# Transposed activations by transposing DMAs in place of TensorE transposes and a ScalarE copy

## The chip, the cores and the metric

The kernel runs on the 8 cores of one Trainium2 chip. Each core computes two of the sixteen sequences by itself; nothing passes between cores. The metric is the device time in microseconds of the slowest core, from its first to its last instruction and the little around it.

## The reference

One transformer layer on x of shape 16 x 2048 x 1024, float32: a layer norm, linear attention and a tree-routed feed-forward layer, both fed by the same normalised rows, and their sum added to x.

```python
xn = _layernorm(x, axis=-1)
x = x + _L0_attn_ref(xn, ...) + _L0_ffn_ref(xn, ...)
...
q = split_heads(x @ Wq.T + bq); k = split_heads(x @ Wk.T + bk); v = split_heads(x @ Wv.T + bv)
q = _feature_map(q); k = _feature_map(k)          # x + 1 above 0, else exp(x)
kv = einsum('bhnd,bhnm->bhdm', k, v)
out = einsum('bhnd,bhdm->bhnm', q, kv) / maximum(einsum('bhnd,bhd->bhn', q, k.sum(2)), EPS)
return out @ Wo.T + bo
...
logits = x @ W_in.T + b_in                        # 8 trees of 255 nodes
decisions = logits > 0; acts = silu(logits)
return (acts * nodes_on_the_decided_path) @ W_out.T
```

## The kernel before

A core has two sequences, called batches in the code, of 16 tiles of 128 rows each. Matmuls take bfloat16 operands and contract over the 1024 features, so they need xn transposed, features on the partitions: `s_xnt[g]` holds that for a group g of four tiles, as 8 blocks of 128 features by 512 rows.

For each batch, the first stage ("stage A" below; the loop over t in lines 539 to 550) goes over the 16 tiles. For tile t TensorE is given, in this order: `stage_k(t)` (16 matmuls, line 276), `stage_kv(t - 1)` (16 small matmuls that add up K^T V of all heads in one PSUM slot, line 324), `transpose_xn(t + 1)` (8 transposes against an identity into a PSUM slot, line 249), and `stage_v(t)` (16 matmuls, line 300). ScalarE copies the transposes from PSUM to `s_xnt` (line 254). `stage_phik(t)` makes the feature map of K: DVE adds the bias (line 285), ScalarE takes exp (line 288), DVE joins the two (line 290). `stage_vcopy(t)` copies V on ScalarE (line 309). Then `ln(t + 2)` normalises a tile that lies two ahead: statistics on DVE (lines 224 to 227), the reciprocal deviation on ScalarE (lines 229 and 232), and xn in bfloat16 on DVE (line 234), into one of two buffers `s_xn[k]`, k = t mod 2. Each engine works off its own queue in this program order, and waits on semaphores.

Then four groups of four tiles each pass through three further stages, which read `s_xnt[g]`: the query projection with its normaliser (line 387 on), the tree logits (line 437) with path selection (line 466), and the output (lines 487 and 498) with the residual add (line 507). The product of K^T V with Wo is formed once per batch, in place of Wo, so Wo is loaded anew for the second batch (line 627).

DMAs have two issuers. POOL issues the weights at the start (lines 193 and 198), 20 MB read as float32 and written as bfloat16. SP issues everything else in program order: loads of x (`load_x`, line 160; three buffers `s_x`, used first for the layer norm and, reloaded, for the residual) and stores of y (line 510). `next_load(s)` issues the load that lies three ahead in the order of use, as soon as its buffer is free: after the `ln` that read it, or after its y store has landed. At the end of batch 0 (`nxt`, lines 618 to 636) the first two tiles of batch 1 are normalised among the last two output tiles, and the first is transposed there (line 629).

The bookkeeping is by hand: `em.sig` makes an instruction raise a semaphore and returns the event, `em.wait` makes an engine wait for one. `xn_ev[t]` is the event that xn of tile t stands, `xn_free[k]` that its buffer may be overwritten, `xnt_ev[t]` that its part of `s_xnt` stands; `stage_k(t)` and `q_pair` wait for the latter.

Of the kernel before, what the change touches and what calls it, by code (L numbers as in the profile page):

```python
# [15 lines left out]
TPB = 16  # L16
# [63 lines left out]
def build_nc():  # L80
# [22 lines left out]
    def sb(name, cols, dt):  # L103
        return nc.alloc_sbuf_tensor(name, [128, cols], dt).ap()
# [7 lines left out]
    s_xnt = [sb(f"s_xnt{g}", 4096, BF16) for g in range(NG)]  # L112
# [3 lines left out]
    s_xn = [sb(f"s_xn{i}", D, BF16) for i in range(2)]  # L116
    s_dec = [sb(f"s_dec{i}", 512, BF16) for i in range(2)]
    s_ident = sb("s_ident", 128, BF16)
# [23 lines left out]
    em = Em(nc)  # L142
    names = ["sc", "sbk", "sbv", "swq", "swo", "swin", "swout", "st", "sv", "ss"]
    names += [f"sx{i}" for i in range(3)] + [f"so{i}" for i in range(3)]
    names += [f"swk{c}" for c in range(8)] + [f"swv{c}" for c in range(8)]
    for s in names:
        em.sem(s)
    T, V, S, Y, G = (em.eng[e] for e in "TVSYG")

    pp = [nc.alloc_psum_tensor(f"p{i}", [128, 1024], F32).ap() for i in range(4)]  # L150
    ppb = [p.bitcast(BF16) for p in pp]
# [5 lines left out]
    def load_x(s, t):  # L157
        i = s % 3
        em.wait("Y", x_free[i])
        d = Y.dma_start(out=s_x[i], in_=x_d[128 * t:128 * (t + 1), :])  # L160
        x_at[s] = (i, em.sig(d, f"sx{i}", 16))

    def seq_a(t):
        return t + (TPB if t >= TPB else 0)

    def seq_b(t):
        return t + (TPB if t < TPB else 2 * TPB)

    load_x(0, 0)
    for dst, src in ((s_ident, ident_d), (s_path, path_d), (s_thr, thr_d),  # L170
                     (s_bcol, bcol_d)):
        i = Y.dma_start(out=dst, in_=src)
        ev_c = em.sig(i, "sc", 16)
# [9 lines left out]
    for a in range(2):  # L183
        i = Y.dma_start(out=s_bv[64 * a:64 * a + 64, :],
                        in_=bass.AP(tensor=bv_d.tensor, offset=bv_d.offset + 512 * a,
                                    ap=[[0, 64], [1, 512]]))
# [4 lines left out]
    for s_w, w_d, nm, evs in ((s_wk, wk_d, "swk", ev_wk), (s_wv, wv_d, "swv", ev_wv)):  # L191
        for c in range(8):
            i = G.dma_start(out=s_w[:, 1024 * c:1024 * (c + 1)],
                            in_=w_d[128 * c:128 * (c + 1), :])
# [14 lines left out]
    i = V.memset(s_cns[:, 2:3], -1.0)  # L209
    ev_cns = em.sig(i, "sv")  # L210
    em.wait("V", ev_c)
    i = V.tensor_scalar(s_bq1, s_bcol[:, 0:8], 1.0, None, ALU.add)
# [5 lines left out]
    xn_ev = {}  # L218
# [21 lines left out]
    slot_free = [None] * 4  # L240
    xnt_ev = {}

    def transpose_xn(t, slot, half):
        k = t % 2
        g, q = (t % TPB) // 4, t % 4
        em.wait("T", xn_ev[t], slot_free[slot], ev_c)
        pb = ppb[slot][:, 1024 * half:1024 * (half + 1)]
        for c in range(8):
            i = T.transpose(pb[:, 128 * c:128 * (c + 1)],  # L249
                            s_xn[k][:, 128 * c:128 * (c + 1)], s_ident)  # L250
        e = em.sig(i, "st")
        xn_free[k] = e
        em.wait("S", e)
        i = S.copy(s_xnt[g].rearrange("p (c j) -> p c j", c=8)[:, :, 128 * q:128 * (q + 1)],  # L254
                   pb.rearrange("p (c j) -> p c j", c=8))
        e = em.sig(i, "ss")
        slot_free[slot] = e
        xnt_ev[t] = e

    def s_vh(k):  # L260
        return s_v[k].rearrange("p (h j) -> p h j", h=NH)
# [107 lines left out]
    def take():  # L369
        s = ring[0] % 4  # L370
        ring[0] += 1
        return s
# [140 lines left out]
    def next_load(s):  # L513

        n = s + 3
        if n >= 4 * TPB:
            return
        b, r = n // (2 * TPB), n % (2 * TPB)
        load_x(n, b * TPB + r % TPB)
# [2 lines left out]
    m_ev = [None] * 8  # L522
    ln(0)
    next_load(0)
    transpose_xn(0, 2, 0)
    ln(1)
    next_load(1)
    ev_o3 = None
    ev_attn = None
    for b in range(NB):  # L530
        t0 = b * TPB

        em.wait("V", ev_bk)
        e = em.sig(V.tensor_scalar(s_bk1, s_bk1, 1.0, None, ALU.add), "sv")
        ev_bk1 = e
        em.wait("V", ev_o3)
        V.memset(s_vh(0)[:, :, 64:65], 1.0)
        ev_ones = em.sig(V.memset(s_vh(1)[:, :, 64:65], 1.0), "sv")
        for t in range(t0, t0 + TPB):
            ev_k = stage_k(t)  # L540
            if t > t0:
                stage_kv(t - 1, ev_ones)
            if t + 1 < t0 + TPB:
                transpose_xn(t + 1, 2, (t + 1) % 2)
            ev_v = stage_v(t)
            ev_pk = stage_phik(t, ev_k, ev_bk1)
            kv_in[t] = (ev_pk, stage_vcopy(t, ev_v))
            if t + 2 < t0 + TPB:
                ln(t + 2)
                next_load(seq_a(t + 2))  # L550

        ring[0] = 0
        for g in range(NG):
            G_ = b * NG + g
            last_g = g == NG - 1
            q_pair(G_, 0)
            if g == 0:
                stage_kv(t0 + TPB - 1, ev_ones)
                ev_kb, ev_bd = stage_bd(b)
            q_pair(G_, 1)  # L560
            n0 = n_mm(0, ev_kb)
            n_mul(0, n_act(0, *n0))
            q_pair(G_, 2)
            n1 = n_mm(1, ev_kb)
            n_mul(1, n_act(1, *n1))
            q_pair(G_, 3)
            if g == 0:
                s = take()
                em.wait("T", slot_free[s], ev_bd)
                for j in range(8):  # L570
                    i = T.transpose(ppb[s][:, 128 * j:128 * (j + 1)],
                                    s_bd[:, 128 * j:128 * (j + 1)], s_ident)
                e = em.sig(i, "st")
                em.wait("V", e)
                ev_bdt = em.sig(V.tensor_copy(s_bdt, ppb[s][:, 0:1024]), "sv")
                slot_free[s] = ev_bdt
            n2 = n_mm(2, ev_kb)
            n_mul(2, n_act(2, *n2))
            L = {0: l_mm(G_, 0)}
            n3 = n_mm(3, ev_kb)  # L580
            ev3 = n_act(3, *n3)
            mask_ev = [None] * 8
            dec = {}
            silu = {}
            ev_bdt_use = None
            for p in range(8):
                if p > 0:
                    L[p] = l_mm(G_, p)
                    cs, ce = c_mm(p - 1, dec[p - 1])
                if g == 0:  # L590

                    s = take()
                    em.wait("T", slot_free[s], ev_bdt, ev_wo)
                    for half in range(2):
                        i = T.matmul(pp[s][:, 512 * half:512 * (half + 1)],
                                     s_bdt[:, 128 * p:128 * (p + 1)],
                                     s_wo[:, 1024 * p + 512 * half:1024 * p + 512 * (half + 1)],
                                     start=True, stop=True)
                    ev_bdt_use = em.sig(i, "st")
                if g == 0 or 2 <= p <= 5:  # L600
                    em.wait("V", ev_bdt_use)
                    V.memset(s_msk[96:128, 1024 * p:1024 * p + 512], 1.0 if p == 0 else 0.0)
                dec[p] = l_dec(p, *L[p])
                if p == 0:
                    n_mul(3, ev3)
                    S.preload_act_table_set(SET_SILU)
                silu[p] = l_silu(p, *L[p], dec[p], rn_free[1])
                if p > 0:
                    mask_ev[p - 1] = c_mask(p - 1, cs, ce, silu[p - 1])
                if g == 0:  # L610
                    em.wait("S", ev_bdt_use)
                    m_ev[p] = em.sig(S.copy(s_wo[:, 1024 * p:1024 * (p + 1)], pp[s]), "ss")  # L612
                    slot_free[s] = m_ev[p]
            if not (last_g and b == NB - 1):
                S.preload_act_table_set(SET_LN)
            for i_ in range(4):
                t = t0 + 4 * g + i_
                nxt = last_g and b + 1 < NB
                s = take()
                ev_attn = o_attn(i_, s)  # L620
                if i_ == 0:
                    cs, ce = c_mm(7, dec[7])
                    mask_ev[7] = c_mask(7, cs, ce, silu[7])
                if nxt and i_ == 3:
                    ev_bk = load_bk(ev_attn)
                    em.wait("G", ev_attn)
                    ev_wo = load_w(s_wo, wo_d, "swo", 8, D)
                    ts = take()
                    transpose_xn(t0 + TPB, ts, 0)
                ev_o3 = o_ffn(i_, s, mask_ev)  # L630
                if nxt and i_ >= 2:
                    ln(t0 + TPB + i_ - 2)
                o_add(t, s, ev_o3)
                next_load(seq_b(t))
                if nxt and i_ >= 2:
                    next_load(seq_a(t0 + TPB + i_ - 2))
    em.wait("Y", *[(f"so{i}", em.cnt[f"so{i}"]) for i in range(3)])
    return nc

# [42 lines left out]
```

How the kernel before makes its waits and increments, by code:

```python
    def wait(self, e, *evs):  # L64
        for ev in evs:
            if ev is None:
                continue
            s, v = ev
            if v <= self.seen[e][s]:
                continue
            self.eng[e].wait_ge(self.sems[s], v)
            self.seen[e][s] = v
# [1 line left out]
    def sig(self, inst, s, k=1):  # L74
        self.cnt[s] += k
        inst.then_inc(self.sems[s], k)
        return (s, self.cnt[s])
```

## Time and profile before

| | |
|---|---|
| median of 3 runs | 1048.99 us (1048.43 to 1049.04) |
| profiled execution | 1049.5 us, span 1048.5 us on its slowest core |
| spans of the 8 cores | 1043.8 to 1048.5 us |
| TensorE busy | 982.1 us, 94% of the span |
| DVE busy | 461.6 us, 44% |
| ScalarE busy | 341.3 us, 33% |
| moved by DMA | 71.47 MB |

Busy time is counted from the start to the end of each instruction. Matmuls are pipelined, so the mean duration of one (379 ns for 512 columns) is longer than the distance from one to the next; for what a matmul costs in a run of them, take the distance of the starts. The granted clock is TensorE's, as a share of 2.4 GHz; its mean over the execution is 0.984 on the slowest core.

### The profile page before, as it was taken

The page shows a single profiled execution, that of the slowest core. Times are in us where ns is not written, and L with a number is a line of the kernel's source. Part 1 is how long each engine was busy: PE and PEld are TensorE (multiplying, and loading weights), DVE is VectorE, ACT ScalarE, POOL GpSimd, SP SyncE. Part 2 cuts the span into 40 slices and gives each one's busy share as a digit, 9 for nine tenths or more (in the row PEclk, how much of TensorE's full clock was granted, in tenths as well). Part 3 has the DMA queues.
Part 4 walks back from the last instruction along what each step waited for, and adds up shares of the span by engine and source line. Part 5 has one row for each costly group of instructions (what it writes and reads, how often), then busy time and mean ns, then how long its engine had stood idle before and what let it go on. Part 6 is the DMA issues. An engine that isn't in the chain of part 4 may idle for free.

```text
span 1048.5 us, 13091 instructions; the slowest of 8 cores (1043.8 to 1048.5 us)
## 1 busy us (share of the span) xinstructions
PE 982.1 (94%) x5104; PEld 447.8 (43%) x5104; DVE 461.6 (44%) x652; ACT 341.3 (33%) x448; POOL 13.5 (1%) x25
## 2 busy tenths in 40 slices
PE   1699998999999999999969999989999999999998
PEld 0244443444444444444424444434444444444443
DVE  2256655641561263065125566465136306514621
ACT  1144443630540262063004444455125206303410
POOL 4000000000000000000000000000000000000000
PEclk9899998999999999999989999989999999999999
DMA  9999930003101200210273222100220031022011
GB/s 184 182 196 207 194 97 1 1 1 104 57 1 62 100 1 21 101 40 2 80 164 100 79 61 65 36 1 1 65 97 1 21 100 41 1 81 81 1 41 61
DMA packets 23436, 71.47 MB, mean 68 GB/s; under 512 B 2384, under 2 KB 2512, under 8 KB 23376
## 3 DMA queue, kind: packets, MB, share of 16 engines
q1 hardware_dynamic: 14848, 51.76, 15.1%
q0 software_dynamic: 8528, 18.88, 11.6%
q8 instruction: 42, 0.69, 0.3%
q14 instruction: 18, 0.15, 0.0%
HBM read 72.73 MB, written 16.78 MB: 85 GB/s over the span
## 4 chain that ended last, share of the span: by engine, by line
PE 85%; DMA 6%; DVE 3%; ACT 3%; issue 1%; POOL 1%; ACTq 0%; DVEq 0%; SPq 0%; POOLq 0%
PE p L498 20%; PE p L437 19%; PE p L387 11%; PE p L300 10%; PE p L276 10%; PE p L487 9%; DMA s_wv<-wvt 3%; PE p L466 2%; DMA s_x<-x 2%; PE p L249 1%; PE p L407 1%; DMA y<-s_x 1%; PE p L324 1%; DVE s_phi L425 1%; ACT s_msk L416 1%
## 5 line engine op out<-in xcount | busy, mean ns | idle before, releaser
L437 PE MATMUL p<-s_xnt,s_win 128*128 128x512 bf16 x1024 | 231.4, 379 | 8.2 <-ACT s_msk L457 8.2
L498 PE MATMUL p<-s_wout,s_msk 128*128 128x512 bf16 x1024 | 226.2, 379 | 0.0
L437 PEld LDWEIGHTS p<-s_xnt,s_win 128*128 128x128 bf16 x1024 | 99.8, 98 | 130.4 <-issue 11.5
L498 PEld LDWEIGHTS p<-s_wout,s_msk 128*128 128x128 bf16 x1024 | 100.2, 98 | 120.6
L507 DVE TENSOR_TENSOR s_x<-p,s_x 128x1024 f32<-128x1024 f32 x32 | 39.2, 1224 | 245.0 <-PE p L498 245.0
L276 PE MATMUL p<-s_wk,s_xnt 128*128 128x512 bf16 x512 | 122.4, 393 | 17.7 <-DVE s_x L507 10.1
L392 ACT ACTIVATE s_phi<-p,s_bcol 128x512 bf16<-128x512 f32 x64 | 43.7, 683 | 289.0 <-PE p L387 289.0
L300 PE MATMUL p<-s_wv,s_xnt 128*128 128x512 bf16 x512 | 119.4, 385 | 7.1 <-DMA s_wv<-wvt 7.1
L387 PE MATMUL p<-s_xnt,s_wq 128*128 128x512 bf16 x512 | 119.6, 390 | 1.3 <-DVE s_msk L360 1.3
L476 DVE SCALAR_TENSOR_TENSOR s_msk<-p,s_thr,s_msk 128x512 bf16<-128x512 f32 x128 | 90.1, 745 | 69.4 <-PE p L466 64.5
L487 PE MATMUL p<-s_wo,s_phi 128*128 128x512 bf16 x512 | 116.0, 379 | 1.7 <-ACT s_wo L612 1.7
L276 PEld LDWEIGHTS p<-s_wk,s_xnt 128*128 128x128 bf16 x512 | 51.2, 100 | 84.2 <-issue 28.0
L454 ACT ACTIVATE s_msk<-p,s_bcol 127x512 bf16<-127x512 f32 x64 | 44.0, 687 | 116.9 <-DVE s_dec L448 115.9
L387 PEld LDWEIGHTS p<-s_xnt,s_wq 128*128 128x128 bf16 x512 | 50.9, 100 | 66.4 <-issue 9.7
L487 PEld LDWEIGHTS p<-s_wo,s_phi 128*128 128x128 bf16 x512 | 50.0, 98 | 62.6 <-issue 2.7
L300 PEld LDWEIGHTS p<-s_wv,s_xnt 128*128 128x128 bf16 x512 | 49.0, 99 | 63.0 <-issue 11.7
L290 DVE SCALAR_TENSOR_TENSOR s_msk<-s_phi,s_msk 128x1024 bf16<-128x1024 bf16 x32 | 39.2, 1226 | 57.4 <-ACT s_phi L288 57.4
L254 ACT COPY s_xnt<-p 128x1024 bf16<-128x1024 bf16 x32 | 32.4, 1012 | 92.3 <-PE p L249 92.3
L285 DVE TENSOR_TENSOR s_msk<-p,s_phi 128x1024 f32<-128x1024 f32 x32 | 39.2, 1224 | 32.5 <-PE p L276 32.4
L425 DVE SCALAR_TENSOR_TENSOR s_phi<-s_msk,s_phi 128x1024 bf16<-128x1024 f32 x32 | 39.2, 1225 | 27.9 <-ACT s_msk L419 27.9
L396 DVE SCALAR_TENSOR_TENSOR s_phi<-p,s_bq,s_phi 128x512 bf16<-128x512 f32 x64 | 48.1, 751 | 6.8 <-DVE s_phi L394 0.2
L309 ACT CAST s_msk<-p 128x1024 bf16<-128x1024 f32 x32 | 32.4, 1012 | 55.0 <-PE p L300 55.0
(52 smaller groups left out, 545.0 us busy)
## 6 DMA issues: line engine op xcount, KB each, us to landing
s_x<-x SPq DMA_DIRECT2D x64, 512.0 KB, 3.8
y<-s_x SPq DMA_DIRECT2D x32, 512.0 KB, 2.7
s_wo<-wot POOLq DMA_DIRECT2D x2, 2048.0 KB, 35.5
s_win<-wint POOLq DMA_DIRECT2D x1, 4096.0 KB, 92.5
s_wout<-woutt POOLq DMA_DIRECT2D x1, 4096.0 KB, 124.8
s_wk<-wkt POOLq DMA_DIRECT2D x8, 256.0 KB, 15.2
s_wv<-wvt POOLq DMA_DIRECT2D x8, 256.0 KB, 29.6
s_wq<-wqt POOLq DMA_DIRECT2D x1, 2048.0 KB, 61.6
```

The source lines that it names most:

```text
L276: i = T.matmul(pp[0][:, 512 * half:512 * (half + 1)], s_xnt[g][:, 512 * c + 128 * q:512 * c + 128 * (q + 1)], s_wk[:, 1024 * c + 512 * hal ...
L285: e = em.sig(V.tensor_tensor(s_kf, pp[0], s_bk1, ALU.add), "sv")
L300: i = T.matmul(pp[1][:, 512 * half:512 * (half + 1)], s_xnt[g][:, 512 * c + 128 * q:512 * c + 128 * (q + 1)], s_wv[:, 1024 * c + 512 * hal ...
L387: i = T.matmul(pt, s_wq[:, 1024 * c + 128 * j:1024 * c + 128 * (j + 1)], s_xnt[g][:, 512 * c:512 * (c + 1)], start=(c == 0), stop=(c == 7))
L392: e = em.sig(S.activation(ph, pt, AF.Exp, bias=s_bcol[:, j:j + 1]), "ss")
L396: e = em.sig(V.scalar_tensor_tensor(ph, pt, s_bq1[:, j:j + 1], ph, ALU.add, ALU.max), "sv")
L425: e = em.sig(V.scalar_tensor_tensor(ph, rn, 1.0 / EPS_AT, ph, ALU.min, ALU.mult), "sv")
L437: i = T.matmul(pp[s][:, 512 * ab:512 * (ab + 1)], s_win[:, 2048 * c + c0:2048 * c + c0 + 128], s_xnt[g][:, 512 * c:512 * (c + 1)], start=( ...
L454: e = em.sig(S.activation(s_msk[0:127, 1024 * p:1024 * p + 512], pp[s][0:127, 0:512], AF.Silu, bias=s_bcol[0:127, 8 + 2 * p:9 + 2 * p]), "ss")
L476: e = em.sig(V.scalar_tensor_tensor(m, pp[s][:, 512 * ab:512 * (ab + 1)], s_thr[:, ab:ab + 1], m, ALU.is_ge, ALU.mult), "sv")
L487: i = T.matmul(pp[s][:, 512 * half:512 * (half + 1)], s_phi[:, 512 * j + 128 * i_:512 * j + 128 * (i_ + 1)], s_wo[:, 1024 * j + 512 * half ...
L498: i = T.matmul(pp[s][:, 512 * half:512 * (half + 1)], s_msk[:, 512 * n + 128 * i_:512 * n + 128 * (i_ + 1)], s_wout[:, 1024 * n + 512 * ha ...
```

## The change

`transpose_xn(t)` no longer uses TensorE, PSUM and ScalarE. It has SP wait for `xn_ev[t]` and issue one DMA that reads the 128 x 1024 bfloat16 tile `s_xn[k]` and writes its transpose into the same place of `s_xnt[g]` as before: 8 blocks of 128 features by 128 rows. Two semaphores, one for each `s_xn` buffer, say that it has landed; that event is both `xn_free[k]` and `xnt_ev[t]`.

The calls move. Before, tile t + 1 was transposed in the iteration of tile t, between the small kv matmuls and V. After, tile t + 2 is handed to SP at the end of the iteration of tile t, right behind `ln(t + 2)` and the x load that `next_load` issues. Tiles 0 and 1 of the first batch, and 0 and 1 of the second, are handed over behind their `ln` and `next_load` too; the PSUM slot that was taken for the latter goes.

```diff
--- before.py
+++ after.py
@@ -142,6 +142,7 @@
     em = Em(nc)
     names = ["sc", "sbk", "sbv", "swq", "swo", "swin", "swout", "st", "sv", "ss"]
     names += [f"sx{i}" for i in range(3)] + [f"so{i}" for i in range(3)]
+    names += ["sxt0", "sxt1"]
     names += [f"swk{c}" for c in range(8)] + [f"swv{c}" for c in range(8)]
     for s in names:
         em.sem(s)
@@ -240,21 +241,15 @@
     slot_free = [None] * 4
     xnt_ev = {}
 
-    def transpose_xn(t, slot, half):
+    def transpose_xn(t):
         k = t % 2
         g, q = (t % TPB) // 4, t % 4
-        em.wait("T", xn_ev[t], slot_free[slot], ev_c)
-        pb = ppb[slot][:, 1024 * half:1024 * (half + 1)]
-        for c in range(8):
-            i = T.transpose(pb[:, 128 * c:128 * (c + 1)],
-                            s_xn[k][:, 128 * c:128 * (c + 1)], s_ident)
-        e = em.sig(i, "st")
+        em.wait("Y", xn_ev[t])
+        i = Y.dma_start_transpose(
+            out=s_xnt[g].rearrange("p (c j) -> p c j", c=8)[:, :, 128 * q:128 * (q + 1)],
+            in_=s_xn[k])
+        e = em.sig(i, f"sxt{k}", 16)
         xn_free[k] = e
-        em.wait("S", e)
-        i = S.copy(s_xnt[g].rearrange("p (c j) -> p c j", c=8)[:, :, 128 * q:128 * (q + 1)],
-                   pb.rearrange("p (c j) -> p c j", c=8))
-        e = em.sig(i, "ss")
-        slot_free[slot] = e
         xnt_ev[t] = e
 
     def s_vh(k):
@@ -522,9 +517,10 @@
     m_ev = [None] * 8
     ln(0)
     next_load(0)
-    transpose_xn(0, 2, 0)
+    transpose_xn(0)
     ln(1)
     next_load(1)
+    transpose_xn(1)
     ev_o3 = None
     ev_attn = None
     for b in range(NB):
@@ -540,14 +536,13 @@
             ev_k = stage_k(t)
             if t > t0:
                 stage_kv(t - 1, ev_ones)
-            if t + 1 < t0 + TPB:
-                transpose_xn(t + 1, 2, (t + 1) % 2)
             ev_v = stage_v(t)
             ev_pk = stage_phik(t, ev_k, ev_bk1)
             kv_in[t] = (ev_pk, stage_vcopy(t, ev_v))
             if t + 2 < t0 + TPB:
                 ln(t + 2)
                 next_load(seq_a(t + 2))
+                transpose_xn(t + 2)
 
         ring[0] = 0
         for g in range(NG):
@@ -625,8 +620,6 @@
                     ev_bk = load_bk(ev_attn)
                     em.wait("G", ev_attn)
                     ev_wo = load_w(s_wo, wo_d, "swo", 8, D)
-                    ts = take()
-                    transpose_xn(t0 + TPB, ts, 0)
                 ev_o3 = o_ffn(i_, s, mask_ev)
                 if nxt and i_ >= 2:
                     ln(t0 + TPB + i_ - 2)
@@ -634,6 +627,7 @@
                 next_load(seq_b(t))
                 if nxt and i_ >= 2:
                     next_load(seq_a(t0 + TPB + i_ - 2))
+                    transpose_xn(t0 + TPB + i_ - 2)
     em.wait("Y", *[(f"so{i}", em.cnt[f"so{i}"]) for i in range(3)])
     return nc
```

## Rows read from the trace of the kernel before

**Rows 1.** the chain that ended last by engine, share of the span (page)

```profile
PE 85%; DMA 6%; DVE 3%; ACT 3%; issue 1%; POOL 1%; ACTq 0%; DVEq 0%; SPq 0%; POOLq 0%
```

**Rows 2.** timeline, stage A: start, duration, engine, line, tiles [idle before]

```profile
55.26 3.62 PE L276 MATMUL p<-s_wk,s_xnt 128*128 128x512 bf16 x16
...
58.81 0.44 PE L324 MATMUL p<-s_msk 128*64 128x65 bf16 x16
58.98 1.22 DVE L285 TENSOR_TENSOR s_msk<-p,s_phi 128x1024 f32<-128x1024 f32 x1 [0.42 <-PE p L276]
...
59.18 0.62 PE L249 MATMUL p<-s_ident,s_xn 128*128 128x128 bf16 x8
...
59.64 3.62 PE L300 MATMUL p<-s_wv,s_xnt 128*128 128x512 bf16 x16
59.89 1.01 ACT L254 COPY s_xnt<-p 128x1024 bf16<-128x1024 bf16 x1 [2.25 <-PE p L249]
60.80 1.15 ACT L288 ACTIVATE s_phi<-s_msk,s_cns 128x1024 bf16<-128x1024 f32 x1
...
63.09 3.62 PE L276 MATMUL p<-s_wk,s_xnt 128*128 128x512 bf16 x16
63.20 0.69 DVE L224 BATCH_NORM_STATS2 s_st<-s_x 128x6 f32<-128x512 f32 x1
...
65.58 0.81 DVE L234 TENSOR_SCALAR s_xn<-s_x,s_mv,s_rs 128x1024 bf16<-128x1024 f32 x1 [0.79 <-ACT s_rs L232]
...
70.92 3.62 PE L276 MATMUL p<-s_wk,s_xnt 128*128 128x512 bf16 x16
```

**Rows 3.** DMA busy tenths in 40 slices of the span (page)

```profile
DMA  9999930003101200210273222100220031022011
```

**Rows 4.** the last weights: issue in the timeline, then size and landing

```profile
12.66 1.31 POOL L198 DMA_DIRECT2D s_wout<-woutt  x1
...
s_wout<-woutt POOLq DMA_DIRECT2D x1, 4096.0 KB, 124.8
```

**Rows 5.** DMA queues, 46 to 137 us (two rows), then 560 to 665 us

```profile
q0 software_dynamic: 4789, 11.78, 82.2%
q1 hardware_dynamic: 1584, 5.77, 19.8%
...
q1 hardware_dynamic: 2016, 7.34, 23.8%
```

**Rows 6.** groups: the transposes and the copy; busy us, mean ns | idle before

```profile
L249 PE MATMUL p<-s_ident,s_xn 128*128 128x128 bf16 x256 | 20.2, 223 | 17.0 <-DVE s_xn L234 17.0
...
L254 ACT COPY s_xnt<-p 128x1024 bf16<-128x1024 bf16 x32 | 32.4, 1012 | 92.3 <-PE p L249 92.3
```

**Rows 7.** x loads (line 160), 46 to 80 us, then 137 to 165 us

```profile
DMA to landing us min/median/max: 9.1/9.6/10.2
...
DMA to landing us min/median/max: 3.9/4.0/4.0
```

**Rows 8.** timeline: xn of tile 2

```profile
48.35 0.81 DVE L234 TENSOR_SCALAR s_xn<-s_x,s_mv,s_rs 128x1024 bf16<-128x1024 f32 x1 [10.90 <-ACT s_rs L232]
```

**Rows 9.** start of batch 1: x loads of 529.9 and 552.8; timeline

```profile
L160 SPq DMA_DIRECT2D s_x<-x x2: 327/376/424, 529.9 to 530.3; - x2
...
DMA to landing us min/median/max: 11.2/12.7/14.1
...
545.73 5.79 PE L276 MATMUL p<-s_wk,s_xnt 128*128 128x512 bf16 x16 [10.11 <-DVE s_x L507]
...
552.77 46.23 SPq L160 DMA_DIRECT2D s_x<-x  x8
...
DMA to landing us min/median/max: 3.9/4.3/4.7
...
555.26 3.62 PE L276 MATMUL p<-s_wk,s_xnt 128*128 128x512 bf16 x16
...
571.82 3.62 PE L276 MATMUL p<-s_wk,s_xnt 128*128 128x512 bf16 x16
```

**Rows 10.** a stretch: us, busy by engine, granted clock, DMA share, GB/s

```profile
545.73:548.50 2.77, 2.77 (x7) 0.99 (x8) 0.07 (x1) 0.00 (x0) 0.00 (x0) 0.50 1.07 201
```

## Prediction

> **What bounds the kernel now.** I read the chain of work that ended last first: 85% of it is TensorE and only 6% a DMA [rows 1], so an instruction taken off TensorE is worth its own time, and one that TensorE has to wait for costs its wait. The transposes sit in the stage that makes K, V and the running K^T V (16 tiles of 128 rows per batch, stage A here); the three later stages have none, so the timeline of stage A is next [rows 2]. K of tile 2 starts at 55.26, of tile 3 at 63.09, of tile 4 at 70.92: 7.83 us a tile, with K, the small kv matmuls, the eight transposes and V back to back and no idle TensorE between. The reader is to see a second thing there, a loop two tiles long. K of tile 2 ends at 58.81; DVE adds the bias, ScalarE takes the exponential, DVE finishes phi, and only then do the statistics of tile 4 begin (63.20), because `ln(t+2)` is behind `stage_phik(t)` on both queues. xn of tile 4 stands at 65.58 + 0.81 = 66.39, and its K starts at 70.92. Third view: DMA by slices and by queue. The DMA engines are full for the first eighth of the span [rows 3], by the weights: the last of them is issued at 12.66 and lands 124.8 us later, at 137.5 [rows 4]. Between 46 and 137 us the weight queue takes 82.2% and the x loads 19.8% of all engines [rows 5].
>
> **What is removed.** Eight transposes hold TensorE from 59.18 to 59.64, 0.46 us [rows 2]; there are 256 of them [rows 6], 32 tiles, of which 31 stand in a busy TensorE queue: 31 x 0.46 = 14.3 us at most. The ScalarE copy (32 x 1.012 us [rows 6]) is off the path but not quite free: it runs at 59.89 to 60.90, and the exponential that could start at about 60.3, when the bias add (58.98 + 1.22) is done, starts at 60.80 [rows 2]. Without it, xn comes 0.5 us earlier. The PSUM slot it used is waited for by nobody else here.
>
> **What is added.** One transposing DMA of 256 KB per tile, issued by SP. It adds no new place for SP to wait, since the x load ahead of it in SP's queue waits for the same xn. But that load is issued first, on the same queue, and takes the same engines; behind the transpose stand only x loads for tiles three ahead, and the y stores.
>
> Call D the time from the end of xn to the start of K that uses it. The loop is then K (55.26 to 58.81, 3.55 us) plus the way from there to xn (66.39 - 58.81 = 7.6, less 0.5, so 7.1 us) plus D, for two tiles. TensorE needs 2 x (7.83 - 0.46) = 14.74 us for two tiles. So D is covered up to 14.74 - 3.55 - 7.1 = 4.1 us, and each us above it is paid once per pair of tiles. Before, a pair takes 15.66, so the change breaks even at D = 5.0. Everything hangs on D, which the trace doesn't show.
>
> D with the weights gone: an x load of 512 KB takes 4.0 us from issue to landing [rows 7], and the transpose follows it. Lower end: its own 256 KB go at the rate of the x load's packets, half of 8 packets per engine x 0.198 us (23.8% of 105 us x 16 engines over 2016 packets [rows 5]), so 0.8 us and D = 4.8; if it did not queue behind the load at all, a transfer of that size could land below 4.1. Upper end: one packet of that price for every 256 bytes, 64 per engine, 12.7 us, D = 16.7. I take one packet per row of xn, as the x loads have one per row, 8 per engine, 1.6 us: D = 5.7, nearest to the loads of the same queue. No row excludes a gain.
>
> The Trainium skill, Advanced Engine Details and Errata, section X-Bar Transpose (TRN2), says that transposing DMAs are as fast as regular ones. No run here shows it yet; by that sentence D would be the lower end, 4.8, and the sum below about 1095.
>
> D under the weights: the x loads then land after 9.6 us [rows 7], 5.6 more for 8 packets, 0.7 us for each turn that the weight queue takes. Lower end 9.6 + 0.8 = 10.4; upper end 9.6 + 64 x 0.9 = 67; by the same choice 9.6 + 8 x 0.9, about 17, and if the delay goes by bytes rather than by packets about 13. I take 15.
>
> **The sum, batch 0.** xn of tile 2 is done at 49.16 [rows 8], so K of tile 2 starts at about 64 and not at 55.26. A pair then takes 3.55 + 7.1 + 15 = 25.7, and TensorE idles some 10 us of it in one piece. After an idle stretch of 10.1 us K took 5.79 us and not 3.62 [rows 2, 9], with the granted clock at 0.50, the 1.2 GHz level, in that stretch [rows 10]; 2.2 us more, inside the loop: 27.9 a pair. K of tile 4 is at 92, of tile 6 at 120, and tile 8's transpose is issued at about 133. The weights end at 137.5, so it lands by 137.5 + 5.7 = 143.2. Before, K of tile 8 started at 55.26 + 6 x 7.83 = 102.2: 41 us late. Whatever the start of the kernel loses (tile 0's transpose also queues among the weights) is swallowed there, because that point hangs on the weights' end. From there a pair takes 3.55 + 7.1 + 5.7 = 16.35, 0.7 more than before, three times, and one cold K 2.2: batch 0 is 45 us longer.
>
> **Batch 1.** Tile 16's transpose is issued near 530.7 behind two x loads that take 11.2 and 14.1 us [rows 9], the second landing at about 544.4; K of tile 16 starts at 545.73 for another reason and may be some us late. Tile 17's transpose stands in SP's queue behind a y store that has to land first: the loads ahead of it leave SP at 552.77 and land up to 4.7 us after issue [rows 9], so it lands at about 559.5, where K of tile 17 before started at 555.26. That also absorbs what K of tile 16 lost. This K is cold (+2.2). K of tile 19 follows at 559.5 + 5.75 + 7.1 + 5.7 = 578, against 571.82 [rows 9], 6 us late; six more pairs at 0.7 make it 10. The y stores and loads behind the transposes on SP have three tiles' time, 23 us; I cost them at nothing, and if that cover went, xn itself would be late by the excess.
>
> Sum: 45 + 10 = 55 on the profiled execution's 1049.5 (span 1048.5 and 1.0 around it); the median of the runs is 0.5 less. Forecast 1104.
>
> **Rivals.** (a) The transposes are hidden: the transfer doesn't queue behind the x load, or is served ahead of the other traffic, so that D stays below 4.1 also under the weights. It decides at D = 5.0 in both batches. For it: it is half an x load, and y stores land in less time than loads. Against: every transfer on SP's queue under the weights is slowed, and the x load is ahead in the same queue. Then 14.3 us are saved less some 2 at tile 17: 1037. With D near 5 without the weights and 6 with them it comes out within 2 us of 1049. (b) Small packets: each 256-byte piece is a packet of its own. D = 16.7 without the weights; a pair takes 10.65 + 16.7 + 2.2 = 29.6, 14 more than before. Batch 0: with D near 67 K of tile 2 is at 116, that of tile 4 lands only when the weights are gone, at about 154 and 83 us late, then five pairs, +70; batch 1 seven pairs, +98: 1300. Half that price per packet (D = 10.3) gives 7.5 a pair for seven pairs in batch 1, 52, and with the weights at 41 + 3 x 7.5 + 2, about 65 in batch 0: 1166. For it: a transpose writes other partitions than it reads, so a 2 KB row can't be written as it is read. Against: on the side that is read, the 8 rows of each engine are contiguous 2 KB.
>
> The Trainium skill speaks against the change here: VectorE: DVE Perf Modes, section The three transpose paths, gives 1309 ns for one 128x128 block by DMA against 390 ns by TensorE. The row has 219 ns for TensorE and 0.46 us for eight back to back [rows 2, 6]; eight DMA blocks in a row would be an estimated 10.5 us by that page, D near 14.5 and rival (b).
>
> **Chances.** The forecast's case (D of 4.8 to 8 without the weights, 10 or more with them) 64%; alone it spans 1075 to 1150. Rival (a) hidden 10%, its break-even edge 5%, rival (b) 21%, half of it below 1190. The range 1046 to 1190 leaves out (a) and the worse half of (b). A measurement of this kernel tells 0.2%, about 2 us, from no change: faster 0.10, same 0.05, slower 0.85.
>
> **What would show it.** In the timeline of stage A: no L249 or L254 rows; TensorE's wait for K named as a DMA into s_xnt; a pair of tiles near 28 us before 137 us and 16.4 after; K of 5.8 us after the long waits. In the DMA issues: about 5 to 6 us from a transpose's issue to landing in batch 1, some 15 under the weights. If K never waits for s_xnt, the forecast is wrong by its sign; if the transposes land after 9 us or more in batch 1, it is too low. It is also wrong if the transposes slow the x loads or weights enough to move the later stages.

## The result: 1120 us, 6.9% slower

The changed kernel takes 1120.4 us in the median where the kernel before takes 1049.0; the ratio of the times is 1.069, with a 95% interval of 1.063 to 1.075. The median is that of four executions (1116.5 to 1127.2 us); a fifth, in which the four cores of one die ran at a lower granted clock, took 1218.9 us and is left out. The profiled execution took 1116.6 us, with a span of 1115.6 us on its slowest core, 67.1 us longer than the span before. In what follows spans and starts are from profiled executions, each on its slowest core.

The chain of the changed kernel by engine, then its longest group of waits (engine, line, tile, what it waited for: total us, times, longest):

```profile
PE 68%; DMA 15%; DVE 7%; ACT 5%; issue 3%; SPq 1%; DVEq 0%; ACTq 0%
...
PE p L271 <- DMA s_xnt<-s_xn: 115.1, 18, 41.0
```

TensorE had 85% of the chain [rows 1] and has 68% now. DMAs went from 6% to 15%, and one wait, K for the transposed tile, holds 115.1 us (41.0 of them lie at the very start, where the kernel before also waited). The matmuls of the query projection mark where stage A ends in each batch; their first start, before and after (engine, line, count: durations, first and last start):

```profile
L387 PE MATMUL p<-s_xnt,s_wq x512: 379/379/631, 164.5 to 968.6; 128*128 128x512 bf16 x171
```

```profile
L382 PE MATMUL p<-s_xnt,s_wq x512: 379/379/631, 222.2 to 1036.0; 128*128 128x512 bf16 x171
```

Batch 0's stage A ends 57.8 us later (222.25 against 164.46). All that follows, batch 1's stage A included, adds the other 9.3 us (67.1 - 57.8). K in the timeline of the changed kernel (start, duration, engine, line [idle before]): tiles 0 to 4 of batch 0, with the transposing DMA that SP issues for tile 3 at 70.93; then tiles 8 to 10; then tiles 16, 17, 19 and 31 of batch 1:

```profile
40.95 5.35 PE L271 MATMUL p<-s_wk,s_xnt 128*128 128x512 bf16 x16 [40.95 <-DMA s_xnt<-s_xn]
58.06 5.33 PE L271 MATMUL p<-s_wk,s_xnt 128*128 128x512 bf16 x16 [8.30 <-DMA s_xnt<-s_xn]
...
70.93 7.28 SPq L248 DMA_TRANSPOSE s_xnt<-s_xn  x1
...
79.39 4.91 PE L271 MATMUL p<-s_wk,s_xnt 128*128 128x512 bf16 x16 [12.07 <-DMA s_xnt<-s_xn]
105.35 5.57 PE L271 MATMUL p<-s_wk,s_xnt 128*128 128x512 bf16 x16 [17.12 <-DMA s_xnt<-s_xn]
123.12 5.23 PE L271 MATMUL p<-s_wk,s_xnt 128*128 128x512 bf16 x16 [8.27 <-DMA s_xnt<-s_xn]
...
157.44 3.61 PE L271 MATMUL p<-s_wk,s_xnt 128*128 128x512 bf16 x16 [1.14 <-DMA s_xnt<-s_xn]
164.83 3.62 PE L271 MATMUL p<-s_wk,s_xnt 128*128 128x512 bf16 x16
173.54 3.61 PE L271 MATMUL p<-s_wk,s_xnt 128*128 128x512 bf16 x16 [1.17 <-DVE s_st L226]
...
608.85 6.40 PE L271 MATMUL p<-s_wk,s_xnt 128*128 128x512 bf16 x16 [16.02 <-DMA s_xnt<-s_xn]
618.54 3.62 PE L271 MATMUL p<-s_wk,s_xnt 128*128 128x512 bf16 x16
...
637.25 3.62 PE L271 MATMUL p<-s_wk,s_xnt 128*128 128x512 bf16 x16
...
733.01 3.61 PE L271 MATMUL p<-s_wk,s_xnt 128*128 128x512 bf16 x16 [0.32 <-DMA s_xnt<-s_xn]
```

While the weights load, K follows K after 17 to 26 us where it was 7.83 [rows 2], with waits of 8 to 17 us. With the weights gone, a pair of tiles takes 16.1 us in batch 0 (157.44 to 173.54) and 16.0 in the mean of batch 1 (six pairs from 637.25 to 733.01), where it was 15.66. From issue to landing the transposes take, from 46 to 124 us and then from 620 to 740 us (minimum, median, maximum):

```profile
DMA to landing us min/median/max: 11.6/28.1/34.2
...
DMA to landing us min/median/max: 4.3/4.5/5.2
```

The queues (packets, MB, share of 16 engines) show how the data goes. First SP's queue over the whole execution, of the kernel before and of the changed one; then both queues of the changed one from 46 to 120 us:

```profile
q1 hardware_dynamic: 14848, 51.76, 15.1%
...
q1 hardware_dynamic: 48640, 60.15, 19.2%
...
q0 software_dynamic: 4395, 11.00, 90.5%
q1 hardware_dynamic: 4331, 2.55, 17.9%
```

Before, SP's queue moved 14,848 packets in all. The 33,792 new ones are 1056 for each of 32 transposes, that is 1024 of 256 bytes and 32 more, 64 pieces per engine. And in the loaded stretch both queues moved almost the same number of packets, 4395 and 4331, although the weight queue's carry 2.5 KB each and the other's 0.6 KB in the mean: the counts are those of engines that take the queues turn by turn. One turn, a packet of each, is 74 us / (4395 / 16), 0.27 us. A tile needs 64 turns for its transpose and 8 for its x load: 72 x 0.27 = 19.4 us, and K of tiles 0 to 4 (40.95 to 123.12) is 20.5 us apart in the mean.

### The profile page after: what moved, and what is told of

The parts are those of the page before. It is cut to its first block, busy times and chain, and to the rows that moved or that the text cites. A ratio compares the mean times of both kernels' runs of the same rounds, so it can differ in the third digit from the quotient of the medians.

```text
span 1115.6 us, 12545 instructions; the slowest of 8 cores (1107.6 to 1115.6 us)
## 1 busy us (share of the span) xinstructions
PE 973.2 (87%) x4848; PEld 432.9 (39%) x4848; DVE 461.4 (41%) x652; ACT 312.3 (28%) x416; POOL 13.5 (1%) x25
## 3 DMA queue, kind: packets, MB, share of 16 engines
q0 software_dynamic: 8528, 18.88, 10.4%
## 4 chain that ended last, share of the span: by engine, by line
PE 68%; DMA 15%; DVE 7%; ACT 5%; issue 3%; SPq 1%; DVEq 0%; ACTq 0%
PE p L493 19%; PE p L432 17%; DMA s_xnt<-s_xn 13%; PE p L382 10%; PE p L482 9%; PE p L271 7%; PE p L461 2%; PE p L295 2%; DVE s_msk L280 2%; ACT s_phi L283 1%; PE p L402 1%; DVE s_phi L420 1%; DVE s_xn L235 1%; DVE s_st L225 1%; DMA s_bcol<-bcol 1%
## 5 line engine op out<-in xcount | busy, mean ns | idle before, releaser
L271 PE MATMUL p<-s_wk,s_xnt 128*128 128x512 bf16 x512 | 128.4, 408 | 118.1 <-DMA s_xnt<-s_xn 115.1
L295 PE MATMUL p<-s_wv,s_xnt 128*128 128x512 bf16 x512 | 116.0, 380 | 0.0
L283 ACT ACTIVATE s_phi<-s_msk,s_cns 128x1024 bf16<-128x1024 f32 x32 | 36.7, 1148 | 203.5 <-DVE s_msk L280 203.5
L420 DVE SCALAR_TENSOR_TENSOR s_phi<-s_msk,s_phi 128x1024 bf16<-128x1024 f32 x32 | 39.2, 1225 | 27.9 <-ACT s_msk L414 27.9
L443 DVE TENSOR_SCALAR s_dec<-p,s_bcol 128x512 bf16<-128x512 f32 x64 | 48.0, 750 | 3.6 <-PE p L432 3.0
## 6 DMA issues: line engine op xcount, KB each, us to landing
s_wout<-woutt POOLq DMA_DIRECT2D x1, 4096.0 KB, 115.0
```

The lines of the kernel that those rows point to most:

```text
L271: i = T.matmul(pp[0][:, 512 * half:512 * (half + 1)], s_xnt[g][:, 512 * c + 128 * q:512 * c + 128 * (q + 1)], s_wk[:, 1024 * c + 512 * hal ...
L283: e = em.sig(S.activation(s_e, s_kf, AF.Exp, bias=s_cns[:, 2:3]), "ss")
L295: i = T.matmul(pp[1][:, 512 * half:512 * (half + 1)], s_xnt[g][:, 512 * c + 128 * q:512 * c + 128 * (q + 1)], s_wv[:, 1024 * c + 512 * hal ...
L420: e = em.sig(V.scalar_tensor_tensor(ph, rn, 1.0 / EPS_AT, ph, ALU.min, ALU.mult), "sv")
L443: return em.sig(V.tensor_scalar(s_dec[p % 2], pp[s][:, 0:512], s_bcol[:, 8 + 2 * p:9 + 2 * p], 0.0, ALU.add, ALU.is_gt), "sv")
```

## Experiments

Theory A: under the weights each small packet of the transpose waits for a turn of the weight queue. Rivals: B, the transpose is late because the x load is ahead of it; C, the transposing as such is slow. Then, whether the loop of two tiles and its cover of 4.1 us describes what D costs.

**The transpose ahead of the x load.**

```diff
                 ln(t + 2)
-                next_load(seq_a(t + 2))
                 transpose_xn(t + 2)
+                next_load(seq_a(t + 2))
```

(and the same at the start of the kernel and at the end of batch 0)

> The transpose of tile t+2 is issued ahead of the x load, not behind it, everywhere. Theory A (under the weight loads each small packet of a transpose waits for a turn of the weight queue; the x load ahead of it matters little there): landing under the weights stays at 22 to 33 us (31 before), the stage of K and V in batch 0 ends within 7 us of 222. Theory B (it is late because it queues behind the 512 KB of the x load): landing under the weights falls to 15 us or less and that stage ends 20 us or more earlier. Without the weights B expects the landing to fall from 4.7 to about 3 us, below the cover of 4.1, so that TensorE never waits and 14 tiles of batch 1 and some of batch 0 gain 0.3 to 0.5 us each: the whole kernel 1104 to 1112. If the 4.7 us are the transpose's own, batch 1 stays as it is and the kernel is within 4 us of 1117.

Measured: 1091.1 us in the median, 1.040 of the kernel before (1.037 to 1.042), 29 us less than the changed kernel and below the 1104 to 1112 that theory B gave. The landing times from 46 to 125 us and from 620 to 720 us, and K of two tiles of batch 1 that follow one another:

```profile
DMA to landing us min/median/max: 14.5/26.7/32.7
...
DMA to landing us min/median/max: 3.0/3.1/3.1
...
633.91 3.62 PE L271 MATMUL p<-s_wk,s_xnt 128*128 128x512 bf16 x16
641.29 3.62 PE L271 MATMUL p<-s_wk,s_xnt 128*128 128x512 bf16 x16
```

Each theory holds in its own stretch. Without the weights, 1.4 of the 4.5 us were the load ahead (B); at 3.1 the transpose is covered, TensorE doesn't wait, and a tile takes 7.38 us, which is the 7.83 - 0.46 = 7.37 worked out ahead. Under the weights the landing barely moves (A). Stage A of batch 0 ends at 208.9, 13 us earlier, more than A's 7: 4.4 of them are there at tile 5, whose K starts at 127.70 and not at 132.12, and the shorter tiles from there on give the other 8.9. Batch 1 gives 11.4 more (K of tile 16 to K of tile 31 takes 112.8 us and not 124.2): 4 in its first three tiles and 0.6 for each of the other twelve, more than the 0.3 to 0.5 expected.

**The later weights held back.**

```diff
-    ev_wo, ev_wq, ev_win, ev_wout = (the four loads at the start)
+        if b == 0:                          # behind stage A of batch 0
+            em.wait("G", xnt_ev[TPB - 1])
+            ev_wq = load_w(...); ev_wo = ...; ev_win = ...; ev_wout = ...
```

> The 12 MB of weights for the later stages (Wq, Wo, W_in, W_out) are issued only once the last transpose of batch 0 has landed; the stages behind then wait for them, so the total says nothing and only the stage of K and V in batch 0 is compared. Theory A: from the end of Wk and Wv (about 40 us) on, a transpose lands 4.5 to 5.5 us after issue, a pair of tiles takes about 16 us, and the 15 tiles after the first take about 120 us, not 176. If transposes are slow for a reason of their own in batch 0 (theory C), they keep landing after 24 to 34 us.

Measured: from 46 to 124 us the transposes land as they do in batch 1, and K waits a microsecond per pair (K of tiles 3 to 5):

```profile
DMA to landing us min/median/max: 4.4/4.5/5.3
...
69.59 3.62 PE L267 MATMUL p<-s_wk,s_xnt 128*128 128x512 bf16 x16
78.11 3.61 PE L267 MATMUL p<-s_wk,s_xnt 128*128 128x512 bf16 x16 [0.97 <-DMA s_xnt<-s_xn]
85.49 3.62 PE L267 MATMUL p<-s_wk,s_xnt 128*128 128x512 bf16 x16
```

K of tile 15 starts at 166.60, 115.7 us behind K of tile 1; the changed kernel takes 156.8 us for these 14 tiles (58.06 to 214.86). At 8.3 us a tile that is near the 120 us for 15 tiles that theory A gave. It is the weights. (The start writes 16 MB of weights in bfloat16, 32 MB as read in float32; the 20 MB named in the section on the kernel before is wrong. The 12 MB held back are counted as written.) The whole took 1094.9 us in its one run, although the later stages then waited 10.4 us for Wq and 12.4 us for W_in.

**A plain copy in place of the transpose, in pieces of 256 bytes.** The transposition is left out of the computation.

```diff
-        i = Y.dma_start_transpose(
+        i = Y.dma_start(
             out=s_xnt[g].rearrange("p (c j) -> p c j", c=8)[:, :, 128 * q:128 * (q + 1)],
-            in_=s_xn[k])
+            in_=s_xn[k].rearrange("p (c j) -> p c j", c=8))
```

> A plain DMA copies xn to the same place of s_xnt in pieces of 256 bytes; nothing is transposed, so the transposition is left out of the computation. Theory A: 1024 packets as the transpose, so the same 24 to 34 us under the weights, and the stage of K and V in batch 0 ends at 215 to 228. Theory C (the transposing itself is what is slow): landing under the weights drops to 10 to 14 us, as an x load, and the stage ends 25 us or more earlier. Without the weights: A 4 to 5 us, C 3 us or less.

**A plain copy in rows of 2 KB.** The transposition is left out again, and `s_xnt` holds the tiles one behind the other.

```diff
-        i = Y.dma_start_transpose(out=(8 pieces of 128 columns), in_=s_xn[k])
+        i = Y.dma_start(out=s_xnt[g][:, 1024 * q:1024 * (q + 1)], in_=s_xn[k])
...
-    s_xnt[g][:, 512 * c + 128 * q:512 * c + 128 * (q + 1)]
+    s_xnt[g][:, 1024 * q + 128 * c:1024 * q + 128 * (c + 1)]
-    s_xnt[g][:, 512 * c:512 * (c + 1)]
+    s_xnt[g].rearrange("p (q c j) -> p c q j", q=4, c=8)[:, c]
```

> As the copy in 256-byte pieces, but s_xnt is laid out so that each row of xn stays one run of 2 KB (8 packets per engine, not 64); the transposition is left out, and the matmuls that read four tiles at once read them in four runs. Theory A: landing under the weights 8 to 14 us, the stage of K and V in batch 0 ends at 180 to 200. Theory C: the same as the copy in 256-byte pieces. If neither the packets nor the transposing but the queue order sets it, 24 to 34 us as before.

Landing from 46 to 124 us, of the copy in 256-byte pieces, with its queues from 46 to 120 us:

```profile
DMA to landing us min/median/max: 10.7/27.3/33.8
...
q0 software_dynamic: 4452, 11.12, 90.2%
q1 hardware_dynamic: 4287, 2.55, 16.8%
```

and of the copy in rows of 2 KB, with K of tiles 2 to 4:

```profile
DMA to landing us min/median/max: 9.9/10.8/15.6
...
60.78 5.20 PE L269 MATMUL p<-s_wk,s_xnt 128*128 128x512 bf16 x16 [6.56 <-DMA s_xnt<-s_xn]
69.75 3.62 PE L269 MATMUL p<-s_wk,s_xnt 128*128 128x512 bf16 x16
87.40 5.54 PE L269 MATMUL p<-s_wk,s_xnt 128*128 128x512 bf16 x16 [10.10 <-DMA s_xnt<-s_xn]
```

The copy in small pieces behaves as the transpose does: 27.3 against 28.1 us to landing, equal turns again, stage A's end at 221.4 against 222.2, and 4.5 us in batch 1 for both. Its whole execution took 1112.0 us against 1116.6, a difference smaller than that between the cores of one execution (spans of 1107.6 to 1115.6 us). C is refuted: nothing measured here shows a cost of the transposing itself beyond a copy of the same pieces. The same bytes in rows of 2 KB land in 10.8 us, and stage A ends at 200.9, just outside the expected 180 to 200. The bytes are the same and only their cut into packets differs, so under the weights it is the packets that cost. The Trainium skill, DMA: Bandwidth & Descriptors, section Queues, rings and completion order, says that each engine goes round its queues packet by packet, where a packet of that page holds several descriptors (the orders to move one piece). The one-to-one counts agree with the round; how many of the profile's packets an engine takes at a time, no run here shows.

**xn one tile earlier.** The queue order of the changed kernel, with `ln(t + 2)`, its load and its transpose ahead of `stage_phik(t)`.

```diff
             ev_v = stage_v(t)
-            ev_pk = stage_phik(t, ev_k, ev_bk1)
-            kv_in[t] = (ev_pk, stage_vcopy(t, ev_v))
             if t + 2 < t0 + TPB:
                 ln(t + 2)
                 next_load(seq_a(t + 2))
                 transpose_xn(t + 2)
+            ev_pk = stage_phik(t, ev_k, ev_bk1)
+            kv_in[t] = (ev_pk, stage_vcopy(t, ev_v))
```

> All transposes by DMA, behind the x load, as in the changed kernel; only ln(t+2) with its load and transpose stands ahead of stage_phik(t), so xn is made one tile earlier. Theory (D is covered up to the length of the loop): without the weights the cover grows from 4.1 to about 11 us, D of 5.2 is hidden, and a tile takes 7.4 us in batch 1 from tile 18 on, not 8.0. Under the weights: if the latency of one transpose sets the pace, the loop loses some 9 of its 42 us and K follows K after 15 to 17 us, not 20; if the engines' rate sets it (one transpose per 20 us or so), it stays at 19 to 21 us and the landing time grows.

Measured: 1098.8 us in its one run. K of tiles 1 to 3 under the weights with the landing of all from 46 to 130 us, and K of two tiles of batch 1:

```profile
58.55 5.99 PE L271 MATMUL p<-s_wk,s_xnt 128*128 128x512 bf16 x16 [7.42 <-DMA s_xnt<-s_xn]
79.15 5.93 PE L271 MATMUL p<-s_wk,s_xnt 128*128 128x512 bf16 x16 [10.68 <-DMA s_xnt<-s_xn]
105.59 6.36 PE L271 MATMUL p<-s_wk,s_xnt 128*128 128x512 bf16 x16 [16.57 <-DMA s_xnt<-s_xn]
...
DMA to landing us min/median/max: 9.9/35.9/45.7
...
634.96 3.62 PE L271 MATMUL p<-s_wk,s_xnt 128*128 128x512 bf16 x16
642.35 3.62 PE L271 MATMUL p<-s_wk,s_xnt 128*128 128x512 bf16 x16
```

Without the weights the longer cover hides the same landing (4.6 us) and a tile takes 7.39 us. Under them nothing is won: K starts within 0.5 us of the changed kernel's at tiles 1 to 3, and the transposes, handed over earlier, take longer to land (35.9 us in the median and not 28.1). It is the engines' rate and not the latency of one transpose that sets the pace there, the second of the two outcomes that were written down.

**TensorE where the engines are full, DMAs elsewhere.** Tiles 0 to 12, 16 and 17 are transposed as in the kernel before, the other 17 by DMA as in the changed one.

```diff
+    PE_TILES = set(range(13)) | {16, 17}
+    def transpose_pe(t, slot, half):      # the function of the kernel before
+        if t not in PE_TILES:
+            return
...
     def transpose_xn(t):
+        if t in PE_TILES:
+            return
```

> Tiles 0 to 12 (those made while the weights load) and 16 and 17 (the start of batch 1) are transposed by TensorE and copied by ScalarE at the places of the kernel before; the other 17 tiles by DMA, behind the x load. If the weights and the start of batch 1 are what the change loses by, 65 of the 70 us come back. With D of 5.2 against the break-even of 5.0 the rest is a wash: 1047 to 1053. The rival that batch 1 gains by itself: 1043 or less.

Measured: 1056.8 us, ratio 1.0067 (1.0051 to 1.0084), 4 us above the range expected. K of tiles 17 to 20 of batch 1:

```profile
551.33 3.62 PE L294 MATMUL p<-s_wk,s_xnt 128*128 128x512 bf16 x16
564.73 6.35 PE L294 MATMUL p<-s_wk,s_xnt 128*128 128x512 bf16 x16 [5.85 <-DMA s_xnt<-s_xn]
574.85 3.62 PE L294 MATMUL p<-s_wk,s_xnt 128*128 128x512 bf16 x16
583.19 3.61 PE L294 MATMUL p<-s_wk,s_xnt 128*128 128x512 bf16 x16 [0.79 <-DMA s_xnt<-s_xn]
```

The first DMA of a batch that starts on TensorE still pays its latency once here: tile 18's x load is late, its transpose is issued at 559.98, and K waits 5.85 us and is cold, that is, it runs partly at TensorE's lower clock (6.35 us and not 3.62). From tile 19 to tile 31 (574.85 to 670.85) a tile takes 8.0 us, 0.17 more than before.

**The same, with the DMA ahead of the x load.**

```diff
                 ln(t + 2)
-                next_load(seq_a(t + 2))
                 transpose_xn(t + 2)
+                next_load(seq_a(t + 2))
```

> As the split by tiles (TensorE for 0 to 12, 16 and 17), with each transposing DMA issued ahead of the x load. D of 3.2 is under the cover of 4.1, so each of 17 tiles gives back its 0.46 us on TensorE: 1049 - 7.8 = 1041, from 1040 to 1043. The rival that the gain is off the path or given back later: 1046 or more.

Measured: 1041.7 us, ratio 0.9931 (0.9909 to 0.9953): 0.7% below the kernel before, and the fastest here. K of tiles 18 to 20:

```profile
561.08 3.61 PE L294 MATMUL p<-s_wk,s_xnt 128*128 128x512 bf16 x16 [1.64 <-DMA s_xnt<-s_xn]
568.46 3.62 PE L294 MATMUL p<-s_wk,s_xnt 128*128 128x512 bf16 x16
575.85 3.62 PE L294 MATMUL p<-s_wk,s_xnt 128*128 128x512 bf16 x16
```

The 7.8 us of TensorE time that 17 tiles gave up come back whole, as expected.

**The same again, with xn one tile earlier.** The edit is that of the kernel with the earlier `ln`.

> As the split by tiles with the DMA first, and ln(t+2) ahead of stage_phik(t). If the cover is already enough without it, no gain over that kernel: within 1 us of it. If some waits are left over there, up to 2 us faster. If the earlier ln delays phi and with it the kv matmuls, slower.

Measured: 1056.4 us, ratio 1.0062 (1.0050 to 1.0075): 15 us lost to the kernel before it. A tile of batch 0 that TensorE transposes:

```profile
95.49 0.62 PE L254 MATMUL p<-s_ident,s_xn 128*128 128x128 bf16 x8
...
96.21 1.01 ACT L259 COPY s_xnt<-p 128x1024 bf16<-128x1024 bf16 x1 [2.64 <-PE p L254]
97.11 0.30 ACT L230 ACTIVATE s_rs<-s_mv,s_cns 128x1 f32<-128x1 f32 x1
...
97.88 0.81 DVE L235 TENSOR_SCALAR s_xn<-s_x,s_mv,s_rs 128x1024 bf16<-128x1024 f32 x1 [2.37 <-ACT s_rs L233]
98.61 1.22 DVE L303 TENSOR_TENSOR s_msk<-p,s_phi 128x1024 f32<-128x1024 f32 x1
...
99.97 0.81 PE L294 MATMUL p<-s_wk,s_xnt 128*128 128x512 bf16 x3 [0.41 <-DVE s_msk L303]
```

This is the third outcome that was written down. Where TensorE transposes, the ScalarE copy stands ahead of the layer norm's ScalarE steps, and DVE's xn waits 2.37 us for them where it waited 0.79 [rows 2]. The bias add of phi (L303), now behind xn on DVE, starts 3.5 us behind the end of K (95.1) where it was 0.2 [rows 2], and the next K waits for the PSUM slot which that add empties. A tile takes 8.39 us (91.58 to 99.97), 0.56 more than before, eleven times. At the start of batch 1 the same order puts phi behind a late x load, another 9.9 us of wait in one piece. Of the two kernels here with the earlier `ln`, only the one with DMA transposes alone gains by it.

## Why the prediction was right, and where it was off

The direction and the place were right, 1104 against 1120, most of it in batch 0 under the weights. The sizes of the terms were partly luck: batch 0 was put too low (45 us, 57.8 measured), batch 1 came out right by errors that cancel, and the packets were counted wrong. By its steps:

- **What is saved.** 0.46 us per tile, on the path: shown by the 7.38 to 7.39 us tiles of the kernels in which the transpose is covered.
- **The loop and its cover of 4.1 us.** Right without the weights. D there is 4.5 from issue plus about 0.5 from xn to issue, 5.0 to 5.2, not 5.7: the pair took 16.0 to 16.1 and not 16.35. At 3.1 from issue all is hidden.
- **One packet per row of xn.** This choice was wrong: it is one per 256 bytes, 64 per engine, as in rival (b). That rival's price was wrong too. It took 0.198 us for a small packet without the weights [rows 5]; a transpose lands 4.5 us after issue in spite of its 64, no later than the copy in rows of 2 KB. So D without the weights came out near by luck: too few packets at too high a price made the 1.6 us behind the load, and the 64 take about 1 (4.5 us, and 0.4 between the two issues, less the load's 3.8).
- **D under the weights, 15.** It was 24 to 34 us, and a pair took 38 to 47 us (40.95 to 79.39, 58.06 to 105.35) and not 27.9. The turn that the weight queue takes was put at 0.7 us, from the added landing time of an x load [rows 7]; from the packet counts it is 0.27. Too few packets at too high a price gave half of the true sum. Eight turns of 0.27 make only 2.2 of the 5.6 us that an x load lost under the weights; what the rest is stays open. With 8 packets, the case that was assumed, the loop holds: the 2 KB copy has D of about 0.5 + 10.8, a pair of 3.55 + 7.1 + 11.3 + 2.2 = 24.1, and its K of tiles 1 and 9 (46.39 and 143.94) are 12.2 us a tile apart. Even with 8 packets D was nearer to 11 than to 15.
- **The pace under the weights.** With 72 turns a tile the loop is not the limit any more, the engines are. The forecast had no such term; that xn one tile earlier changed nothing under the weights shows it.
- **The point that hangs on the weights' end.** The weights landed at 127.7 (115.0 us after issue) instead of 137.5; SP's queue had moved 2.55 MB in 74 us by then where it moved 5.77 in 91 before [rows 5]. But only five tiles were through by then where the forecast had eight: K of tile 8 came at 157.4 and not at 143.2. K of tile 8 was 55 us late and not 41, so batch 0 lost 57.8 us, not 45.
- **Cold K, 2.2 us.** K after the waits took 4.9 to 5.6 us, 1.3 to 2.0 more than 3.62. The granted clock of the stretch from 58.06 to 63.30 was 0.67, part of it at the 1.2 GHz level:

```profile
58.06:63.30 5.24, 5.24 (x16) 1.87 (x16) 0.00 (x0) 0.00 (x0) 0.00 (x0) 0.67 1.08 197
```

- **Batch 1, 10 us.** 9.3 measured, by another way. Against a kernel before that starts 57.8 us later, K of tile 16 is 5.3 us late (608.85), of tile 17 5.5 (618.54 against 555.26 [rows 9]), of tile 19 7.6 (637.25 against 571.82 [rows 9]) and of tile 31 9.4. The forecast had the loss at tile 17, whose transpose stands behind a y store. That transpose did land when the forecast said (612.13 + 5.5 = 617.6, or 559.8 without the 57.8; forecast 559.5), but nobody waited for it. The wait, 16.02 us, was at tile 16, whose transpose took 20.6 us to land beside the second load of Wo (586.5 to 608.1); the forecast had only said that this K may be some us late. Then six pairs cost 0.3 us each and not 0.7. More at the start and less in the pairs make the same sum: that the term fits so well is luck. The landing of the two transposes issued from 580 to 620 us:

```profile
DMA to landing us min/median/max: 5.5/13.1/20.6
```

- **Rival (a)** fails by D of 24 and more under the weights; without them it missed by one position in a queue. The Trainium skill, VectorE: DVE Perf Modes, section The three transpose paths, would have made eight blocks an estimated 10.5 us; the whole DMA lands in 4.5, so the measurement decides. (The 219 ns that the prediction sets beside it is a median; the mean in [rows 6] is 223.)

Why the transposes hold SP for 3 to 12.6 us each under the weights and 1.24 us without, where the plain copy of the same pieces held it 0.6 from 46 us on, stays open. The two land alike and end stage A within 0.8 us of each other, so it costs next to nothing here.

## What to carry to other kernels

Price a DMA that is added to a loop by three things from the profile: the length of the loop it stands in, what is ahead of it in its own queue, and the number of its packets in the stretches where other queues keep the engines full. Here 64 small packets per engine cost nothing on idle engines (4.5 us to landing, as for 8 long ones) and much on full ones (27.3 us against 10.8), so move work to the DMA engines only in the stretches where the profile shows them idle; and put the short transfer that someone waits for ahead of the long one that nobody waits for yet.

## What was not expected of the hardware

Between a backlogged queue of 2.5 KB packets and one mostly of 256-byte packets the engines moved one for one (4395 to 4331 packets in 74 us), so the queue of small packets got 19% of the bytes (2.55 of 13.55 MB). The weights lost nothing by it: their queue moved 59 packets per us, and 53 beside the x loads of the kernel before [rows 5]. A transposing DMA from SBUF to SBUF was as fast as a plain copy of the same 256-byte pieces (4.5 us to landing behind an x load, for both); ahead of the x load the transpose took 3.1 us.
